# Small products of an attention kernel: one half a beat, or both halves every second beat

## The chip, the cores and the metric

One core of one Trainium2 chip runs the whole program. The metric is the device time of one execution in microseconds (us), lower is better; of several runs the median is given.

## What is computed

16 sequences of 512 rows by 128 features. Each row is normalized (xn). An attention block with 16 heads of width 8 attends to the sequence itself ("own"), and its output attends to two fixed past states of 256 rows each ("past"); a gate mixes the two. An FFN runs beside it, and the outcome is x + s * silu(ffn).

```python
xn = _layernorm(x)
q, k, v = split(xn @ Wq + bq), split(xn @ Wk + bk), split(xn @ Wv + bv)
ctx = einsum('bhst,bhtd->bhsd', softmax(einsum('bhsd,bhtd->bhst', q, k) * SCALE), v)
output = merge(ctx) @ Wo + bo
rq = split(output @ Wrq + brq); rk, rv = split(past @ Wrk + brk), split(past @ Wrv + brv)
rctx = einsum('pbhst,pbhtd->pbhsd', softmax(einsum('bhsd,pbhtd->pbhst', rq, rk) * SCALE), rv)
recursive = merge(rctx).mean(axis=0)
gate = sigmoid(concat([output, recursive]) @ Wg + bg)
s = output * (1 - gate) + recursive * gate
h = silu(xn @ (w_gate/127).T) * (xn @ (w_up/127).T)
return x + s * silu(h @ (w_down/127).T)
```

## The kernel before

**Tiles.** The scores of one attention of one sequence are 16 heads by 4 blocks of 128 queries: 64 tiles of 128 x 512. Each is computed twice by TensorE, with queries on the partitions into an MX bank, from which VectorE takes the row maxima (`take_maxima`, L979), and later with keys on the partitions into an SC bank, with the maxima already folded into the operands, from which ScalarE takes the exponentials into `probs` (`probabilities`, L869). MX and SC are rings of three PSUM banks each, so the tile three further on waits for VectorE, or for ScalarE. A maxima tile (L784) and a score tile (L806) use different halves of the TensorE array and run side by side: a **pair**.

**Beats.** A **beat** is four such pairs. The probabilities of one beat are weighed with the values in four products that also run side by side (L823, "the **values**" below), accumulated in the bank CT over 4 or 8 beats and then copied to U by ScalarE (L880). `weigh_values` of a beat stands in the next beat, behind its second pair, and waits for the fourth exponential of its own beat.

**Slots.** A **slot** is 16 beats: the exponentials of one attention beside the maxima of another, four beats ahead. In the steady part two slots make one sequence: the odd one takes the exponentials of "own" i, the even one those of "past" i-1. Slots are written out by hand as tables (`odd_slot`, `even_slot`, L151 to L174): `small` says which small task TensorE does in which beat, `pool` and `sync` are the lists that GpSimd and the DMA queue of SyncE work off in order.

**Small tasks.** All other products go through one bank Z: q, k, v, o, rq, gate, three blocks each of "ffn gate" and "ffn up", "ffn y", the transpose of xn, and four transposes of maxima ("max own 0" and so on), which go by DMA (L558) into the operands of the score tiles. The twelve kinds in `COLUMN_PARTS` come in two halves of 256 columns, each its own task at the end of its own beat; Z is filled again only when ScalarE or VectorE has taken the half before. ScalarE takes Z at the end of the same beat, behind its fourth exponential (a copy to `flat_q` and the like, L903 and L926, a tanh for "ffn gate", "ffn y" and the gate, L937 and L934, `values`, L919). For "ffn gate", "ffn up" and "ffn y" VectorE makes a step of its own (L1018, L1022, L1027) in the next beat, behind one reduce ("ffn up") or two.

Of the kernel before, what the change touches and what calls it, by code (L numbers as in the profile page):

```python
# [120 lines left out]
class Slot:  # L121

    def __init__(self, probs, maxima, small, pool, sync, inverses={}):
        self.probs, self.maxima, self.small = probs, maxima, small
        self.pool, self.sync, self.inverses = pool, sync, inverses

    def maxima_of(self, b):


        if self.probs is None:
            return (self.maxima, b) if self.maxima and b < BEATS - LAG else None
        if b < LAG:
            return self.probs, BEATS - LAG + b
        return (self.maxima, b - LAG) if self.maxima else None

# [24 lines left out]
def even_slot(i):  # L164

    small = {0: [("ffn up 3", i + 1)], 1: [("ffn gate 4", i + 1)], 2: [("ffn gate 5", i + 1)], 3: [("ffn up 4", i + 1)],
             4: [("ffn up 5", i + 1)], 5: [("max past 1", i - 1)], 6: [("ffn y 0", i + 1)], 7: [("o 0", i)],
             8: [("o 1", i)], 9: [("rq 0", i)], 10: [("rq 1", i)], 11: [("ffn y 1", i + 1)],
             12: [("max own 0", i + 1)], 13: [("v 0", i + 1)], 14: [("v 1", i + 1)]}
    pool = [("max past 1", i - 1), ("norm own", i), ("xn", i + 2), ("max own 0", i + 1), ("split rq", i)]  # L170
    sync = [("keep own 1", i), ("sums own", i), ("store out", i - 2), ("load late", i - 1), ("turn own", i), ("keep past 0", i - 1),
            ("max past 1", i - 1), ("keep past 1", i - 1), ("sums past 0", i - 1), ("turn past 0", i - 1),
            ("keep past 2", i - 1), ("max own 0", i + 1), ("stack rq", i), ("store g", i + 1)]
    return Slot(("past", i - 1), ("own", i + 1), small, pool, sync, {3: ("own", i), 11: ("past 0", i - 1)})  # L174


def numbered(*tasks):
# [126 lines left out]
def all_slots():  # L304
    steady = []
    for n in range(FIRST_PAIR, BATCH - 3):
        steady += [odd_slot(n), even_slot(n)]
    steady[0].sync.insert(3, ("store g", FIRST_PAIR))
    return first_slots() + steady + last_slots()


def build(nc, x, xT, past, weights, columns, rows, w_gate, w_up, w_down, out):
    with ExitStack() as ctx:
# [350 lines left out]
        def _(pe):  # L664
# [160 lines left out]
                                            stop=(beat % per == per - 1), skip_group_check=True)  # L825
                last.then_inc(beats_done, 1)

            def run(slots, before, pending, U_before):
                for k, slot in enumerate(slots):
                    E = slot.probs  # L830
                    for b in range(BEATS):
                        M = slot.maxima_of(b)
                        for j in range(QUAD):
                            if M:
                                maxima_tile(*M[0], stage(*M[0]), M[1], j)
                            if E:
                                score_tile(*E, stage(*E), b, j)
                            if j == (1 if M else 3) and pending:
                                kind, i, beat = pending
                                weigh_values(kind, i, stage(kind, i), beat, U_before)  # L840
                                per = BEATS // UROUNDS[kind]
                                if beat % per == per - 1:
                                    U_before = (kind, UROUNDS[kind] * i + (beat // per + 1))
                        for name, i in slot.small.get(b, ()):

                            small_task(name, i, None if before and before == part_before(name, i, slot.small[b]) else before)
                            before = (name, i)
                        if k < 2 and b in slot.small:
                            keep_busy(FILL if M else AFTER.get(order(slot.small[b][0][0])[0], 0))
                        elif k < 2 and M:  # L850
                            keep_busy(FILL)
                        pending = (*E, b) if E else None
# [2 lines left out]
            keep_busy(18)  # L855
            AFTER = {"xnT": 2, "q": 2, "k": 2, "v": 4, "past T": 2, "past k": 8}
            FILL = 5
            run(all_slots(), None, None, None)


        @block.scalar
        def _(act):
# [76 lines left out]
            def run(slots, pending):  # L939
                for slot in slots:  # L940
                    E = slot.probs
                    for b in range(BEATS):
                        if E:
                            for j in (0, 1):
                                probabilities(*E, stage(*E), b, j)
                        if pending:
                            kind, i, beat = pending
                            per = BEATS // UROUNDS[kind]
                            if beat % per == per - 1:
                                take_contexts(kind, i, stage(kind, i), beat)  # L950
                        if E:
                            for j in (2, 3):
                                probabilities(*E, stage(*E), b, j)
                        for name, i in slot.small.get(b, ()):
                            small_task(name, i, last_part(name, i, slot.small[b]))
                        pending = (*E, b) if E else None

# [303 lines left out]
```

## Time and profile before

| | us |
|---|---|
| runs (three): lowest, median, highest | 1522.11, 1525.8, 1527.08 |
| the profiled execution | 1524.13 |
| its span, first to last instruction | 1522.3 |
| TensorE busy (matmuls) | 1460.6 (96%) |
| VectorE busy | 1375.8 (90%) |
| ScalarE busy | 1260.8 (83%) |
| GpSimd busy | 622.7 (41%) |

The mean granted clock of TensorE is 0.997 of full speed. A matmul's end in the trace is modelled, so where an engine's work is put together below it goes by starts: from the start of one instruction to the start of the next.

### The profile page before, as it was taken

What the parts mean: (1) busy time and instruction counts of PE and PEld (TensorE: products, weight loads), DVE (VectorE), ACT (ScalarE), POOL (GpSimd) and SP (SyncE); (2) the same over time, 40 slices, a digit from 0 to 9 for tenths busy, and PEclk for the clock granted to TensorE, in tenths of its full rate; (3) what the DMA queues carried; (4) which work ended last, traced back from release to release, by engine and by line L of the source; (5) the groups of instructions that cost most, each with busy time, mean ns of one, the idle gap of its engine ahead of it and who ended that gap; (6) DMA issues with size and microseconds to landing.
All of it is one profiled execution on the core that took longest, in us unless ns stands there. A gap on an engine that the chain in (4) does not pass through costs nothing.

```text
span 1522.3 us, 28193 instructions
## 1 busy us (share of the span) xinstructions
PE 1460.6 (96%) x9680; PEld 433.2 (28%) x9680; DVE 1375.8 (90%) x2366; ACT 1260.8 (83%) x2587; POOL 622.7 (41%) x896
## 2 busy tenths in 40 slices
PE   7999999999999999999999999999999999999886
PEld 6522222222222222222222222222222222322222
DVE  7899999899999989999999999989999999999972
ACT  4488888888888888888888888888888889888886
POOL 5552405244444335444344445335444364311322
PEclk9999999999999999999999999999999999999998
DMA  6322433243424333252343424333252344213320
GB/s 143 72 50 67 108 90 85 82 92 85 105 69 106 91 89 76 81 105 79 94 100 85 93 68 109 89 87 81 79 111 76 94 97 109 59 38 86 86 75 30
DMA packets 128589, 130.09 MB, mean 85 GB/s; under 512 B 37057, under 2 KB 96577, under 8 KB 128449
## 3 DMA queue, kind: packets, MB, share of 16 engines
q1 hardware_dynamic: 128448, 128.31, 34.8%
q8 instruction: 78, 1.28, 0.3%
q14 instruction: 63, 0.51, 0.1%
HBM read 39.72 MB, written 34.01 MB: 48 GB/s over the span
## 4 chain that ended last, share of the span: by engine, by line
PE 72%; DVE 21%; ACT 3%; issue 2%; POOL 1%; DMA 0%; ACTq 0%; SPq 0%; DVEq 0%; POOLq 0%
PE CT L823 28%; PE MX L784 26%; DVE top_past L979 10%; DVE top_own L979 8%; PE Z L764 3%; PE Z L759 2%; ACT probs L869 2%; PE Z L761 1%; PE Z L756 1%; PE Z L750 1%; PE Z L752 1%; PE Z L736 1%; PE Z L739 1%; DVE hT L1022 1%; PE SC L806 1%
## 5 line engine op out<-in xcount | busy, mean ns | idle before, releaser
L869 ACT ACTIVATE probs<-SC 128x512 f32<-128x512 f32 x2024 | 1099.0, 604 | 171.3 <-PE SC L806 167.5
L979 DVE TENSOR_REDUCE top_own<-MX 128x1 f32<-128x512 f32 x1000 | 626.2, 683 | 63.3 <-PE MX L784 61.1
L979 DVE TENSOR_REDUCE top_past<-MX 128x2 f32<-128x512 f32 x1024 | 639.7, 684 | 38.1 <-PE MX L784 28.4
L784 PE MATMUL MX<-stack_k,stack_q 64*128 64x512 bf16 x1000 | 309.1, 382 | 12.1 <-DVE top_own L979 8.7
L806 PE MATMUL SC<-stack_q,stack_k 64*128 64x512 bf16 x1024 | 318.1, 382 | 0.3
L784 PE MATMUL MX<-stack_rk,stack_rq 64*128 64x512 bf16 x960 | 295.7, 382 | 9.6 <-DVE top_past L979 8.3
L806 PE MATMUL SC<-stack_rq,stack_rk 64*128 64x512 bf16 x960 | 300.0, 382 | 0.2
L823 PE MATMUL CT<-probs,past_values 128*32 128x512 f32 x2048 | 272.7, 605 | 7.6 <-ACT probs L869 4.8
L823 PE MATMUL CT<-probs,values 128*32 128x512 f32 x2048 | 272.7, 605 | 1.0
L784 PEld LDWEIGHTS MX<-stack_k,stack_q 64*128 64x128 bf16 x1000 | 61.0, 93 | 301.3 <-DVE top_own L979 273.3
L1127 POOL CAST top_parts_own<-top_own 128x32 bf16<-128x32 f32 x32 | 6.8, 212 | 339.5 <-DVE top_own L979 339.4
L784 PEld LDWEIGHTS MX<-stack_rk,stack_rq 64*128 64x128 bf16 x960 | 59.4, 93 | 298.3 <-DVE top_past L979 255.6
L1127 POOL CAST top_parts_past<-top_past 128x64 bf16<-128x64 f32 x32 | 7.6, 238 | 265.9 <-DVE top_past L979 265.9
L937 ACT ACTIVATE tanh_f<-Z 128x256 f32<-128x256 f32 x128 | 49.3, 389 | 39.4 <-PE Z L764 21.4
L761 PE MATMUL Z<-xnT,wffn 128*128 128x256 f32 x192 | 65.3, 424 | 3.8 <-DVE tanh_f L1018 2.0
L823 PEld LDWEIGHTS CT<-probs,past_values 128*32 128x32 f32 x2048 | 40.3, 108 | 100.1 <-ACT probs L869 80.7
L759 PE MATMUL Z<-xnT,wffn 128*128 128x256 f32 x192 | 65.5, 425 | 2.9 <-DVE hT L1022 0.6
L823 PEld LDWEIGHTS CT<-probs,values 128*32 128x32 f32 x2048 | 40.3, 108 | 98.5 <-ACT probs L869 79.0
L880 ACT ACTIVATE U<-CT 128x512 f32<-128x512 f32 x96 | 57.3, 597 | 12.5 <-PE CT L823 5.2
L806 PEld LDWEIGHTS SC<-stack_q,stack_k 64*128 64x128 bf16 x1024 | 64.4, 93 | 5.7 <-ACT probs L869 5.0
L806 PEld LDWEIGHTS SC<-stack_rq,stack_rk 64*128 64x128 bf16 x960 | 61.4, 93 | 5.5 <-ACT probs L869 4.7
L513 POOL TENSOR_TENSOR inv_past<-tanh_g,inv_past 128x512 f32<-128x512 f32 x15 | 19.2, 1277 | 100.2 <-ACT tanh_g L934 100.2
(148 smaller groups left out, 1425.9 us busy)
## 6 DMA issues: line engine op xcount, KB each, us to landing
u_d<-U SPq DMA_DIRECT2D x92, 256.0 KB, 3.2
stack_q<-parts_q SPq DMA_DIRECT2D x128, 128.0 KB, 3.2
stack_k<-parts_k SPq DMA_DIRECT2D x128, 128.0 KB, 3.3
stack_rq<-parts_rq SPq DMA_DIRECT2D x120, 128.0 KB, 3.3
ctx_past<-u_d SPq DMA_DIRECT2D x60, 128.0 KB
inv_past<-inv_d SPq DMA_DIRECT2D x60, 128.0 KB
x_in<-x SPq DMA_DIRECT2D x16, 256.0 KB, 3.6
g_d<-g_new SPq DMA_DIRECT2D x16, 256.0 KB, 3.7
```

Source lines behind the costliest of these rows:

```text
L513: ops.tensor_tensor(diff, tanh_g[:], diff, ALU.mult).then_inc(gated_steps, 1)
L736: last = nc.tensor.matmul(Zc, Wk, xnT[i % 2][:, columns], start=True, stop=True)
L759: last = nc.tensor.matmul(Zc, wffn[:, 0, n // 2 * 128:(n // 2 + 1) * 128], xnT[i % 2][:, columns], start=True, stop=True)
L761: last = nc.tensor.matmul(Zc, wffn[:, 1, n // 2 * 128:(n // 2 + 1) * 128], xnT[i % 2][:, columns], start=True, stop=True)
L764: last = nc.tensor.matmul(Zc, wffn[:, 2, b * 128:(b + 1) * 128], hT[:, b, columns], start=(b == 0), stop=(b == NB - 1))
L784: nc.tensor.matmul((MX[BANK[n]] if wide is None else (MX + SC)[wide])[:], qs[rows, pos, st * 128:(st + 1) * 128], ks[rows, pos, :], start= ...
L806: nc.tensor.matmul((SC[BANK[n]] if wide is None else all_banks[wide])[:], ks[rows, pos, st * 128:(st + 1) * 128], qs[rows, pos, :], start= ...
L823: last = nc.tensor.matmul(CT[32 * u:32 * u + 32, :], vals[:, st, (FIRST_HEAD if kind == "own" else PAST_HEAD)[group] + u, :], probs[:, bea ...
L869: nc.scalar.activation(probs[:, beat % PBUF, u, :], (SC[BANK[n]] if wide is None else all_banks[wide])[:], ACT.Exp, scale=SCALE).then_inc( ...
L880: nc.scalar.activation(U[:, n % 2, :], CT[:], ACT.Copy).then_inc(U_filled[kind], 1)
L937: nc.scalar.activation(tanh_f[:, columns], Zc, ACT.Tanh, scale=2.0 if kind == "ffn y" else 0.5).then_inc(tanh_done[kind], 1)
L979: nc.vector.tensor_reduce(top[kind][:, half, :, u % 2, c, st], (MX[BANK[n]] if maxima_bank(s, n) is None else (MX + SC)[maxima_bank(s, n)] ...
```

## The change

The 20 steady slots (sequences 3 to 12, an odd and an even slot each) get tables of their own. Both halves of a product stand in one odd beat, behind its first pair, and even beats have no small task; the transposes of maxima stay at the end of beats 5 and 13 ("max own 0" of the even slot moves from beat 12 to 13). The values of an even beat, which stood behind the second pair of the following odd beat, go to that beat's end; those of an odd beat stay behind the second pair of the even beat. ScalarE takes both halves between the third and the fourth exponential of the odd beat. VectorE's program is written as before: it makes its steps for a beat's products in the beat that follows, behind one reduce or two, so it now makes two at a time, in even beats. The lists of GpSimd and SyncE are the same. The first seven slots and the slots after sequence 12 keep their tables.

```diff
--- before.py
+++ after.py
@@ class Slot @@
-    def __init__(self, probs, maxima, small, pool, sync, inverses={}):
+    def __init__(self, probs, maxima, small, pool, sync, inverses={}, by_two=False):
         self.probs, self.maxima, self.small = probs, maxima, small
+        self.by_two = by_two
...
+def in_front(slot, b):
+    return [t for t in slot.small.get(b, ()) if slot.by_two and not t[0].startswith("max")]
+
+def at_end(slot, b):
+    return [t for t in slot.small.get(b, ()) if t not in in_front(slot, b)]
...
+def both_parts(i, name, n=0):
+    return [(f"{name} {2 * n}", i), (f"{name} {2 * n + 1}", i)]
+
+def odd_slot_by_two(i):
+    small = {1: [("xnT", i + 1)], 3: both_parts(i + 1, "q"), 5: both_parts(i + 1, "k") + [("max own 1", i)],
+             7: both_parts(i + 1, "ffn gate", 0), 9: both_parts(i + 1, "ffn up", 0), 11: both_parts(i + 1, "ffn gate", 1),
+             13: both_parts(i - 2, "gate") + [("max past 0", i - 1)], 15: both_parts(i + 1, "ffn up", 1)}
+    steady = odd_slot(i)
+    return Slot(steady.probs, steady.maxima, small, steady.pool, steady.sync, steady.inverses, True)
+
+def even_slot_by_two(i):
+    small = {1: both_parts(i + 1, "ffn gate", 2), 3: both_parts(i + 1, "ffn up", 2), 5: both_parts(i + 1, "v") + [("max past 1", i - 1)],
+             7: both_parts(i + 1, "ffn y"), 9: both_parts(i, "o"), 11: both_parts(i, "rq"), 13: [("max own 0", i + 1)]}
...
     for n in range(FIRST_PAIR, BATCH - 3):
-        steady += [odd_slot(n), even_slot(n)]
+        steady += [odd_slot_by_two(n), even_slot_by_two(n)]
...
@@ block.tensor, run @@
                             if E:
                                 score_tile(*E, stage(*E), b, j)
-                            if j == (1 if M else 3) and pending:
+                            if j == 0:
+                                small_tasks(slot, b, in_front(slot, b))
+                            if j == (1 if M and not (slot.by_two and b % 2) else 3) and pending:
                                 kind, i, beat = pending
                                 weigh_values(kind, i, stage(kind, i), beat, U_before)
...
-                        for name, i in slot.small.get(b, ()):
-
-                            small_task(name, i, None if before and before == part_before(name, i, slot.small[b]) else before)
-                            before = (name, i)
+                        small_tasks(slot, b, at_end(slot, b))
...
@@ block.scalar, run @@
                             for j in (2, 3):
                                 probabilities(*E, stage(*E), b, j)
-                        for name, i in slot.small.get(b, ()):
+                                if j == 2:
+                                    for name, i in in_front(slot, b):
+                                        small_task(name, i, last_part(name, i, slot.small[b]))
+                        for name, i in at_end(slot, b):
                             small_task(name, i, last_part(name, i, slot.small[b]))
```

`small_tasks` is the old loop over a beat's small tasks, and remembers the last one for the wait on Z.

TensorE in beats 3 to 5 of an odd slot, before: MX and SC are the pair's two tiles, CT the values, Z here a half of k.

```order
L823 MATMUL CT<-probs,values0 32x512 x4
L784 MATMUL MX1<-stack_k0,stack_q0 128x512
L806 MATMUL SC2<-stack_q0,stack_k0 128x512
L784 MATMUL MX2<-stack_k0,stack_q0 128x512
L806 MATMUL SC0<-stack_q0,stack_k0 128x512
L736 MATMUL Z<-xnT1,W 128x256
L784 MATMUL MX0<-stack_rk,stack_rq1 128x512
L806 MATMUL SC1<-stack_q0,stack_k0 128x512
L784 MATMUL MX1<-stack_rk,stack_rq1 128x512
L806 MATMUL SC2<-stack_q0,stack_k0 128x512
L823 MATMUL CT<-probs,values0 32x512 x4
L784 MATMUL MX2<-stack_rk,stack_rq1 128x512
```

The same place with the change:

```order
L768 MATMUL Z<-xnT1,W 128x256 x2
L816 MATMUL MX2<-stack_rk,stack_rq1 128x512
L838 MATMUL SC0<-stack_q0,stack_k0 128x512
L816 MATMUL MX0<-stack_rk,stack_rq1 128x512
L838 MATMUL SC1<-stack_q0,stack_k0 128x512
L816 MATMUL MX1<-stack_rk,stack_rq1 128x512
L838 MATMUL SC2<-stack_q0,stack_k0 128x512
L855 MATMUL CT<-probs,values0 32x512 x4
L776 MATMUL Z<-identb,top_parts_own 128x128
L816 MATMUL MX2<-stack_rk,stack_rq1 128x512
L838 MATMUL SC0<-stack_q0,stack_k0 128x512
L816 MATMUL MX0<-stack_rk,stack_rq1 128x512
```

Both halves (x2) stand behind the beat's first pair, three pairs follow, and the even beat's values and the transpose of maxima are at the end.

ScalarE there, before: `probs` are the exponentials, `flat_k` the copies of k's halves.

```order
L869 ACTIVATE probs<-SC2 128x512
L869 ACTIVATE probs<-SC0 128x512
L903 ACTIVATE flat_k<-Z,cols 128x256
L869 ACTIVATE probs<-SC1 128x512
L869 ACTIVATE probs<-SC2 128x512
L869 ACTIVATE probs<-SC0 128x512
L869 ACTIVATE probs<-SC1 128x512
L903 ACTIVATE flat_k<-Z,cols 128x256
L869 ACTIVATE probs<-SC2 128x512
L869 ACTIVATE probs<-SC0 128x512
```

And with the change:

```order
L909 ACTIVATE probs<-SC2 128x512
L909 ACTIVATE probs<-SC0 128x512
L909 ACTIVATE probs<-SC1 128x512
L943 ACTIVATE flat_k<-Z,cols 128x256 x2
L909 ACTIVATE probs<-SC2 128x512
L951 ACTIVATE topT_own<-Z 128x128
L909 ACTIVATE probs<-SC0 128x512
L909 ACTIVATE probs<-SC1 128x512
L909 ACTIVATE probs<-SC2 128x512
```

The two copies, which stood four exponentials apart, each behind a beat's fourth one, are together ahead of the fourth one of the odd beat.

VectorE at "ffn up" in an even slot, before: `hT` is its step for one half.

```order
L979 TENSOR_REDUCE top_past<-MX1 128x2
L979 TENSOR_REDUCE top_past<-MX2 128x2
L979 TENSOR_REDUCE top_past<-MX0 128x2
L1022 TENSOR_TENSOR hT<-tanh_f,Z 128x256
L979 TENSOR_REDUCE top_past<-MX1 128x2
L979 TENSOR_REDUCE top_past<-MX2 128x2
L979 TENSOR_REDUCE top_past<-MX0 128x2
L979 TENSOR_REDUCE top_past<-MX1 128x2
L979 TENSOR_REDUCE top_past<-MX2 128x2
```

And with the change:

```order
L1022 TENSOR_REDUCE top_past<-MX1 128x2
L1022 TENSOR_REDUCE top_past<-MX2 128x2
L1022 TENSOR_REDUCE top_past<-MX0 128x2
L1065 TENSOR_TENSOR hT<-tanh_f,Z 128x256 x2
L1022 TENSOR_REDUCE top_past<-MX1 128x2
L1022 TENSOR_REDUCE top_past<-MX2 128x2
L1022 TENSOR_REDUCE top_past<-MX0 128x2
L1022 TENSOR_REDUCE top_past<-MX1 128x2
L1022 TENSOR_REDUCE top_past<-MX2 128x2
```

Two steps stand in a row behind the beat's first reduce.

## Rows read from the trace of the kernel before

**Rows 1.** The page, part 1: busy us, share of the span, instructions.

```profile
PE 1460.6 (96%) x9680; PEld 433.2 (28%) x9680; DVE 1375.8 (90%) x2366; ACT 1260.8 (83%) x2587; POOL 622.7 (41%) x896
```

**Rows 2.** ScalarE's instructions on xnT, 240 to 1250 us: durations (ns), first and last start.

```profile
L897 ACT ACTIVATE xnT<-Z x11: 616/616/616, 291.0 to 1200.2; 128x512 f32<-128x512 f32 x11
```

**Rows 3.** The timeline (start us, us, instruction), TensorE in beats with halves of k.

```profile
751.58 1.07 PE L823 MATMUL CT<-probs,values 128*32 128x512 f32 x8
...
752.58 0.39 PE L784 MATMUL MX<-stack_k,stack_q 64*128 64x512 bf16 x1
...
752.80 0.38 PE L784 MATMUL MX<-stack_k,stack_q 64*128 64x512 bf16 x1
...
753.11 0.70 PE L736 MATMUL Z<-xnT,W 128*128 128x256 f32 x2
...
753.74 0.39 PE L784 MATMUL MX<-stack_rk,stack_rq 64*128 64x512 bf16 x1
...
754.28 1.07 PE L823 MATMUL CT<-probs,values 128*32 128x512 f32 x8
```

**Rows 4.** The timeline: VectorE, and maxima tiles that wait for it or release it.

```profile
700.32 0.41 DVE L1022 TENSOR_TENSOR hT<-tanh_f,Z 128x256 f32<-128x256 f32 x1
700.64 3.09 DVE L979 TENSOR_REDUCE top_past<-MX 128x2 f32<-128x512 f32 x5
...
702.60 0.39 PE L784 MATMUL MX<-stack_rk,stack_rq 64*128 64x512 bf16 x1 [0.21 <-DVE top_past L979]
...
703.65 0.41 DVE L1018 SCALAR_TENSOR_TENSOR tanh_f<-tanh_f,Z 128x256 f32<-128x256 f32 x1
...
703.91 0.39 PE L784 MATMUL MX<-stack_rk,stack_rq 64*128 64x512 bf16 x1
...
704.34 2.48 DVE L979 TENSOR_REDUCE top_past<-MX 128x2 f32<-128x512 f32 x4 [0.28 <-PE MX L784]
...
708.26 0.54 DVE L1032 RECIPROCAL sums_own<-sums_own 128x64 f32<-128x64 f32 x1
```

**Rows 5.** The timeline: a transpose of maxima, and values that wait for an exponential.

```profile
758.43 1.09 ACT L869 ACTIVATE probs<-SC 128x512 f32<-128x512 f32 x2 [0.27 <-PE SC L806]
...
758.51 0.23 PE L744 MATMUL Z<-identb,top_parts_own 128*128 128x128 bf16 x1
...
758.68 0.39 PE L784 MATMUL MX<-stack_rk,stack_rq 64*128 64x512 bf16 x1
...
759.57 1.06 PE L823 MATMUL CT<-probs,values 128*32 128x512 f32 x8
```

**Rows 6.** The timeline, TensorE: half of "ffn y", half of the gate, next pairs.

```profile
715.51 1.56 PE L764 MATMUL Z<-hT,wffn 128*128 128x256 f32 x6
...
717.00 0.39 PE L784 MATMUL MX<-stack_k,stack_q 64*128 64x512 bf16 x1
...
783.70 0.70 PE L756 MATMUL Z<-oT,W 128*128 128x256 f32 x2
...
784.76 0.39 PE L784 MATMUL MX<-stack_rk,stack_rq 64*128 64x512 bf16 x1
```

**Rows 7.** The timeline, ScalarE: exponentials, then a tanh or a copy, then exponentials.

```profile
704.37 1.08 ACT L869 ACTIVATE probs<-SC 128x512 f32<-128x512 f32 x2 [0.72 <-PE SC L806]
705.34 0.39 ACT L937 ACTIVATE tanh_f<-Z 128x256 f32<-128x256 f32 x1
...
751.30 0.48 ACT L903 ACTIVATE flat_q<-Z,cols 128x256 f32<-128x256 f32 x1
...
751.66 1.10 ACT L869 ACTIVATE probs<-SC 128x512 f32<-128x512 f32 x2
```

**Rows 8.** The timeline (SyncE's queue, next slot's first score) and the DMA issues.

```profile
782.10 1.34 SPq L558 DMA_DIRECT2D stack_rq<-topT_past  x2
...
787.47 0.39 PE L806 MATMUL SC<-stack_rq,stack_rk 64*128 64x512 bf16 x1
...
sums_past<-u_d SPq DMA_DIRECT2D x30, 32.0 KB, 2.1
```

More of the change, by code:

```diff
@@ L174, in even_slot @@
     return Slot(("past", i - 1), ("own", i + 1), small, pool, sync, {3: ("own", i), 11: ("past 0", i - 1)})
+def both_parts(i, name, n=0):
[9 more added lines that the diff above has]
+             7: both_parts(i + 1, "ffn y"), 9: both_parts(i, "o"), 11: both_parts(i, "rq"), 13: [("max own 0", i + 1)]}
+    steady = even_slot(i)
+    return Slot(steady.probs, steady.maxima, small, steady.pool, steady.sync, steady.inverses, True)
 def numbered(*tasks):
@@ L826, in weigh_values, with small_tasks, run @@
                 last.then_inc(beats_done, 1)
-            def run(slots, before, pending, U_before):
+            last_small = []
+            def small_tasks(slot, b, tasks):
+                for name, i in tasks:
+                    before = last_small[-1] if last_small else None
+                    small_task(name, i, None if before and before == part_before(name, i, slot.small[b]) else before)
+                    last_small.append((name, i))
+            def run(slots, pending, U_before):
                 for k, slot in enumerate(slots):
@@ L857, in _ @@
             FILL = 5
-            run(all_slots(), None, None, None)
+            run(all_slots(), None, None)
         @block.scalar
```

## The prediction, made before the changed kernel ran

> **What bounds the kernel now.** I read the page's busy shares first: TensorE 96%, VectorE 90%, ScalarE 83% [rows 1], too close together for shares to decide. So I read the timeline of TensorE from start to start. The copy of xnT stands once per sequence and starts at 291.0 and, ten sequences on, at 1200.2 [rows 2]: 90.92 us per sequence, over exactly the 20 slots that change (909.2 us). The other 614.9 us of the profiled execution's 1524.1 (its span is 1522.3) keep their order.
>
> In [rows 3] TensorE goes from a pair (maxima tile and score tile, which run side by side) to the next in 0.22 to 0.23, from a pair to a beat's values in 0.31, from the values to the next pair in 1.00, from a pair to a product in 0.31 and from half a product to the next pair in 0.63. A beat is 2.70 from values to values, with nothing waited for. Per sequence that is 32 x 1.00 for values, 32 x 0.31 and 31 x 0.31 for pairs with values or a product behind them, 65 x 0.225 for the other pairs, and 20.3 for products: 22 halves at 0.63, two of "ffn y" at 1.49 and two gates at 1.06 [rows 6], four transposes of maxima at 0.17 [rows 5], one of xn at about 0.6. Together 86.4, so TensorE waits 4.5 of 90.9. VectorE's reduces start 0.60 apart (five from 700.64 to 703.65), an FFN step adds 0.32 and a reciprocal at most 0.54 [rows 4]: 128 x 0.60 + 14 x 0.32 + 3 x 0.54 = 82.9. TensorE bounds, and VectorE stands 4% behind.
>
> **The change: what TensorE saves.** A second half right behind the first pays no change of shape: three products in a row take 1.49 [rows 6], so each further one takes (1.49 - 0.63) / 2 = 0.43, 0.20 less. 13 products: 2.6. Pairs with a product behind them fall from 31 to 14 (the transposes of maxima now stand behind values), and 17 x 0.085 is 1.4. The floor goes from 86.4 to about 82.3, 4.1 less.
>
> The order of [rows 1] puts TensorE first and [rows 3] leave it no idle time, so a cut in its work could come through whole. The Trainium skill (Perfetto Trace Analysis, Identifying the Most-Contended Engine) says as much: work on the engine with the highest occupancy is what improves a kernel, though it warns of TensorE's own share. By that rule the sum would end here, at 41 us less; by the rows of the next paragraphs it does not, and it stands among the rivals.
>
> **What it adds: the odd beat's values behind ScalarE's copies.** ScalarE now takes both copies of a product between the third and fourth exponential of the odd beat. Call that beat's pairs o0 (ahead of the product) to o3, the even beat's e0 to e3, and let o1 start at 0. TensorE's own way to the odd beat's values, behind e1, is 0.225 + 0.225 + 0.31 + 1.00 + 0.225 + 0.31 = 2.29. ScalarE's: an exponential begins 0.45 after its pair, the next 0.48 later, a copy 0.48 behind that (704.37 to 705.34) [rows 4, 7]; then both copies; then o3's exponential, 0.65 after whose start values may begin (in [rows 5] the second of two, started 758.91, lets them go at 759.57). That is 2.06 + copies. A q copy (0.48) holds the next exponential back 0.36, 0.12 less than it lasts, an FFN tanh (0.39) so 0.27 [rows 7]. So values wait 0.49 behind q, k, o and rq, 0.30 behind three "ffn gate" and "ffn y", some 0.45 behind gate and v (copies between these), 0.25 behind xnT (0.62, so 0.50 [rows 2]), and not behind "ffn up", which ScalarE does not touch: 1.95 + 1.2 + 0.9 + 0.25 = 4.3 per sequence. Before, a copy stood behind the fourth exponential, with two pairs to go before the values. The wait can't be covered: behind the values TensorE has 1.00 + 0.225 + 0.225 + 0.31 + product to the next o1, which ScalarE waits for. Two beats with q take 2.78 + 1.76 + 1.06 = 5.6, against 2 x 2.70 with k in [rows 3].
>
> **Transposes of maxima.** At three odd beats they stand behind a product put out 3 us before, whose second copy starts 1.77 after o1, lasts 0.48 [rows 7] and ends at 2.25; TensorE is there at 1.76. They lose about 0.5, of which 0.3 was to be waited for by the values anyway: 3 x 0.17 = 0.5. Transposes straight behind values stand nowhere in the trace; I take the 1.00 from values to a pair plus 0.17, which is nearest, and from above another 0.31 (a change of shape, as from a pair) at four places, 1.2 per sequence; a gain below 1.00 is left out, since the values' own columns fill it.
>
> **VectorE in pairs.** Both FFN steps now come in the even beat, behind one reduce for "ffn up", two for "ffn gate" and "ffn y". A pair may start 0.75 after the reduce three tiles back (702.60 against the third of the five reduces from 700.64), a reduce 0.43 after its pair [rows 4]. For "ffn up": reduces of o1, o2, o3 at 0.42, 1.02, 1.62, e0 at 2.22, steps at 2.85 and 3.17, e1 at 3.5. The next o0 uses e1's bank: not before 4.25, where TensorE wanted 3.75. Two beats take 5.6 or more rather than 5.1; three of these with one reciprocal among them cost 3 x 0.55 + 0.54 = 2.2. Behind two reduces the steps hold no one up: 0.
>
> **The end of the even slot** (beats 13 to 16) now has no product, and 8 reduces (4.80) outlast TensorE's 4.0 to 4.1. Two pairs between values are also too few: e2 comes 0.225 + 0.31 + 1.00 = 1.54 behind e0, 1.20 of it reduces, so VectorE idles 0.33. Above the floor lie, per pair of beats: 11 and 12 by 0.4 (VectorE, late from the wait behind rq, holds the next o1 by e2's bank until 4.94 rather than 4.5), 13 and 14 by 1.25 (5.35 for 4.1), 15 and 16 by 0.85 (4.8 for 4.0), xn's beats by 0.3: 2.8.
>
> Sum: 82.3 + 4.3 + 0.5 + 2.2 + 2.8 = 92.1 per sequence against 90.9; x 10 is +12 us, to 1536 against the profiled 1524.1 and **1538** against the median of the runs shown (1525.8, on which I put it). The terms overlap least sure in the last two; if VectorE alone set those beats, without its own idling, they would fall from 5.0 to 3.0 and the sequence to 90.1.
>
> Of what else moves: "max own 0" is transposed a beat later, as late as "max past 0" already was. That one's DMAs are issued from 782.10 to 783.44 and land 2.1 later (as the sums of the same size do), against the first score at 787.47 [rows 8]: two us of room, of which at most 0.5 goes. "stack rq" behind it on SP waits for GpSimd's split in any case. Gate is ready earlier for GpSimd and o later than its input: nothing. What values hand to U keeps its place.
>
> **Rivals.** *VectorE sets the pace and the new waits lie inside its time.* This is the one on the other side. It holds if the even beats' steps and the product's gap never empty VectorE's three banks. For it: its 82.9 already is more than TensorE's new 82.3, and a bank's 0.75 + 0.43 lies under the 1.80 of three reduces. Against it: the gap from o0 to o1 is now 0.31 + 1.06 = 1.37, and with 1.18 more that is 2.55, over 1.80. It decides where ScalarE's wait is under VectorE's own work (FFN beats), not where no step is due. Price: 90.1 per sequence, 1518.
>
> *The full saving arrives*: waits stay at 4.5 on a floor of 82.3, so 86.8 per sequence, 41 less: 1485. For it: nothing idles in [rows 3]. Against it: the order of ScalarE's copies, which no other work hides.
>
> *Half and half*: the copies cost 4.0 and the last two terms 4.0 together: 82.3 + 4.0 + 0.5 + 4.0 = 90.8, no change, 1525.
>
> *The slot's first score waits for its maxima*: if transposes lose 2.5 in place of 0.5, each of 20 slots stands some 1 us: +20 on the forecast, 1558. Against it: the two us of room.
>
> **How the numbers follow.** About 0.3% (4.6 us) is what a measurement of this kernel can tell from no change. The forecast, 1538 with 1531 to 1546 around it (the sum's terms are good to some 0.7 per sequence, with the transposes' upper bound to 1.2): 0.62. Slot starts, 1558: 0.09. Slower together: 0.71. Half and half, 1522 to 1530: 0.14, the same. VectorE's pace, 1518 (1513 to 1521): 0.11, and the full saving, 1485: 0.04, faster: 0.15. From 1518 to 1550 lie the forecast, no change, half of VectorE's case: 0.81.
>
> **What would show it.** In the profile after: odd beats' values released by ScalarE's exponentials, 0.65 behind the fourth one's start, in nearly every odd beat with copies, some 0.5 behind q; two beats with k at 5.9 (with its transposes), with rq at 5.6 to 6.0; products 1.06 for both halves; the pair ahead of a product released by a reduce behind "ffn up". TensorE's summed start-to-start work should fall by 4 per sequence and its waits double. The forecast is wrong if the values start 0.31 behind e1, or if the starts of xnT's copy come less than 90.9 apart.

## The result, and the profile after

The changed kernel takes 1542.09 us (median; 1538.96 to 1544.22), the kernel before 1524.79 beside it: a ratio of 1.0115, 95% interval 1.0102 to 1.0128. The forecast was 1538 in 1518 to 1550. The length of a steady sequence, from the first score of an odd slot to that of the next odd slot, went from 90.93 to 92.70: 17.7 us over the ten that change, so nearly all of the difference lies where the order changed.

The page after, part 1 (busy us, share of the span, instructions), answers to [rows 1]; below it the chain of work that ended last, by engine, and the copies of xnT, which answer to [rows 2]:

```profile
PE 1433.6 (93%) x9680; PEld 451.2 (29%) x9680; DVE 1376.5 (89%) x2366; ACT 1258.7 (82%) x2587; POOL 620.8 (40%) x896
...
PE 56%; DVE 26%; ACT 13%; issue 4%; POOL 1%; DMA 0%; ACTq 0%; SPq 0%; POOLq 0%; DVEq 0%
...
L937 ACT ACTIVATE xnT<-Z x11: 618/658/658, 294.8 to 1220.4; 128x512 f32<-128x512 f32 x11
```

In the kernel before, the chain was:

```profile
PE 72%; DVE 21%; ACT 3%; issue 2%; POOL 1%; DMA 0%; ACTq 0%; SPq 0%; DVEq 0%; POOLq 0%
```

TensorE is busy for 27 us less than before, and the program is 17 us longer: the work was saved, and the time went into waiting. In the chain ScalarE's share went from 3% to 13% and VectorE's from 21% to 26%. (The eleventh copy of xnT stands in the first unchanged slot, 1.4 earlier in it than the others in theirs, so the row gives 92.56 where the slots give 92.70.)

Who waits, from 290 to 1200 us: first what TensorE waits for in the kernel before, then after (sum in us, times, longest).

```profile
PE MX L784 <- DVE top_own L979: 7.5, 30, 0.3
PE MX L784 <- DVE top_past L979: 2.1, 10, 0.2
```

```profile
PE MX L816 <- DVE top_own L1022: 16.5, 59, 0.6
PE CT L855 <- ACT probs L909: 16.4, 58, 0.3
PE MX L816 <- DVE top_past L1022: 8.2, 30, 0.3
PE Z L776 <- ACT tanh_g L974: 6.0, 10, 0.6
PE Z L776 <- ACT values L959: 5.5, 10, 0.6
PE Z L776 <- ACT flat_k L943: 4.7, 10, 0.5
```

Two kinds of wait are new: values (CT) for an exponential, and the transposes of maxima (Z, L776) for a copy. The third, maxima tiles for VectorE, went from 9.6 to 24.7.

The timeline after (start us, us, instruction) in the two beats with q answers to [rows 3, 7]:

```profile
761.50 1.13 PE L766 MATMUL Z<-xnT,W 128*128 128x256 f32 x4
...
762.57 0.39 PE L816 MATMUL MX<-stack_k,stack_q 64*128 64x512 bf16 x1
...
763.44 1.06 PE L855 MATMUL CT<-probs,values 128*32 128x512 f32 x8
764.00 0.84 ACT L943 ACTIVATE flat_q<-Z,cols 128x256 f32<-128x256 f32 x2
...
764.66 0.38 PE L816 MATMUL MX<-stack_rk,stack_rq 64*128 64x512 bf16 x1
...
764.71 1.59 ACT L909 ACTIVATE probs<-SC 128x512 f32<-128x512 f32 x3
...
765.38 1.06 PE L855 MATMUL CT<-probs,values 128*32 128x512 f32 x8 [0.33 <-ACT probs L909]
```

Both halves take 761.50 to 762.57, 1.07, as worked out (1.06). ScalarE's two copies start at 764.00, the fourth exponential behind them at 764.71, and the odd beat's values at 765.38, 0.67 behind its start.

A pair of beats from its odd beat's start, in the slots as the trace has them (mean of ten, in the last row of nine, since the tenth runs into an unchanged slot; "max": with transposes of maxima; the columns right of "after" belong to the experiments):

```
             after  copies_first  copies_last  steps_two  first_two_ring
odd   xnT     5.48      5.48         5.48        5.48         5.22
slot  q       5.62      5.34         5.34        5.62         5.34
      k, max  5.91      5.31         6.40        5.91         5.32
      gate0   5.45      5.22         5.22        5.45         5.22
      up0     5.78      6.00         6.00        5.31         5.54
      gate1   5.46      5.11         5.10        5.65         5.54
      gate of the mix, max
              6.83      6.72         7.59        6.99         6.45
      up1     5.68      5.68         5.68        5.22         5.22
even  gate2   5.51      5.51         5.51        5.80         5.54
slot  up2     6.00      6.00         6.00        5.38         5.64
      v, max  5.95      5.35         6.44        6.35         5.96
      y       7.18      6.83         6.82        7.18         6.83
      o       5.62      5.58         5.58        5.62         5.58
      rq      5.62      5.34         5.34        5.62         5.34
      max     5.38      5.32         5.26        5.38         5.31
      none    5.22      5.22         5.22        5.22         5.22
sum          92.70     90.00        93.00       92.20        89.28
```

### The profile page after: what moved, and what is told of

Read it like the earlier page. It is cut to its first block, busy times and chain, and to the rows that moved or that the text cites. A ratio compares the mean times of both kernels' runs of the same rounds, so it can differ in the third digit from the quotient of the medians.

```text
span 1542.4 us, 28073 instructions
## 1 busy us (share of the span) xinstructions
PE 1433.6 (93%) x9680; PEld 451.2 (29%) x9680; DVE 1376.5 (89%) x2366; ACT 1258.7 (82%) x2587; POOL 620.8 (40%) x896
## 4 chain that ended last, share of the span: by engine, by line
PE 56%; DVE 26%; ACT 13%; issue 4%; POOL 1%; DMA 0%; ACTq 0%; SPq 0%; POOLq 0%; DVEq 0%
PE CT L855 20%; PE MX L816 18%; DVE top_past L1022 15%; ACT probs L909 8%; DVE top_own L1022 7%; PE Z L796 3%; PE Z L791 2%; PE SC L838 2%; DVE hT L1065 1%; PE Z L788 1%; PE Z L782 1%; PE Z L784 1%; PE Z L768 1%; PE Z L766 1%; PE Z L771 1%
## 5 line engine op out<-in xcount | busy, mean ns | idle before, releaser
L909 ACT ACTIVATE probs<-SC 128x512 f32<-128x512 f32 x2024 | 1086.4, 607 | 202.4 <-PE SC L838 197.6
L838 PE MATMUL SC<-stack_q,stack_k 64*128 64x512 bf16 x1024 | 311.1, 382 | 0.2
L816 PE MATMUL MX<-stack_rk,stack_rq 64*128 64x512 bf16 x960 | 290.0, 382 | 15.2 <-DVE top_past L1022 14.3
L838 PE MATMUL SC<-stack_rq,stack_rk 64*128 64x512 bf16 x960 | 294.1, 382 | 0.2
L816 PEld LDWEIGHTS MX<-stack_k,stack_q 64*128 64x128 bf16 x1000 | 66.4, 94 | 317.8 <-DVE top_own L1022 261.8
L816 PEld LDWEIGHTS MX<-stack_rk,stack_rq 64*128 64x128 bf16 x960 | 63.2, 94 | 302.2 <-DVE top_past L1022 252.1
L838 PEld LDWEIGHTS SC<-stack_q,stack_k 64*128 64x128 bf16 x1024 | 68.3, 94 | 9.0 <-ACT probs L909 1.9
L977 ACT ACTIVATE tanh_f<-Z 128x256 f32<-128x256 f32 x128 | 45.0, 395 | 30.1 <-PE Z L791 20.6
L793 PE MATMUL Z<-xnT,wffn 128*128 128x256 f32 x192 | 57.8, 411 | 2.5 <-DVE tanh_f L1061 1.9
L791 PE MATMUL Z<-xnT,wffn 128*128 128x256 f32 x192 | 57.9, 411 | 1.8 <-DVE hT L1065 0.6
L1244 POOL TENSOR_TENSOR inv_own<-ctx_own,inv_own 128x512 f32<-128x512 f32 x16 | 20.3, 1272 | 68.0 <-DMA inv_own<-inv_d 68.0
```

What stands on the lines that cost most here:

```text
L791: last = nc.tensor.matmul(Zc, wffn[:, 0, n // 2 * 128:(n // 2 + 1) * 128], xnT[i % 2][:, columns], start=True, stop=True)
L793: last = nc.tensor.matmul(Zc, wffn[:, 1, n // 2 * 128:(n // 2 + 1) * 128], xnT[i % 2][:, columns], start=True, stop=True)
L816: nc.tensor.matmul((MX[BANK[n]] if wide is None else (MX + SC)[wide])[:], qs[rows, pos, st * 128:(st + 1) * 128], ks[rows, pos, :], start= ...
L838: nc.tensor.matmul((SC[BANK[n]] if wide is None else all_banks[wide])[:], ks[rows, pos, st * 128:(st + 1) * 128], qs[rows, pos, :], start= ...
L909: nc.scalar.activation(probs[:, beat % PBUF, u, :], (SC[BANK[n]] if wide is None else all_banks[wide])[:], ACT.Exp, scale=SCALE).then_inc( ...
L977: nc.scalar.activation(tanh_f[:, columns], Zc, ACT.Tanh, scale=2.0 if kind == "ffn y" else 0.5).then_inc(tanh_done[kind], 1)
```

## The experiments

All ratios are to the kernel before, timed on the same chip beside each group.

**copies_first**: ScalarE's copies stand ahead of the odd beat's second exponential instead of the fourth.

```diff
                             for j in (0, 1):
                                 probabilities(*E, stage(*E), b, j)
+                                if j == 0:
+                                    for name, i in in_front(slot, b):
+                                        small_task(name, i, last_part(name, i, slot.small[b]))
...
                             for j in (2, 3):
                                 probabilities(*E, stage(*E), b, j)
-                                if j == 2:
-                                    for name, i in in_front(slot, b):
-                                        small_task(name, i, last_part(name, i, slot.small[b]))
```

> The changed kernel with one thing moved: ScalarE takes both copies of a product ahead of the odd beat's second exponential instead of ahead of its fourth. TensorE's and VectorE's order is that of the changed kernel. Theory (ScalarE's copies ahead of o3's exponential hold up the odd beat's values): the copies can start when the product is done, some 0.11 after o1, in a stretch in which ScalarE otherwise waits for o1's scores (0.45). With q that puts o3's exponential at 0.11 + 0.72 + 2 x 0.48 = 1.8 and the values at 2.45 in place of 2.78, with an FFN tanh below TensorE's own 2.29; the transposes of maxima find Z empty. Saved per sequence: 0.32 behind q, o and rq, 0.65 behind k, gate and v (with transposes), 0.3 behind ffn y and 0.2 behind xn: 3.4, of which VectorE gives back some 0.7 where it is then the slower one. 10 x 2.7 = 27 us less than the changed kernel's 1542: 1515 (1509 to 1522), under the kernel before. Rival (the time is lost because TensorE's pairs come in bunches and leave VectorE without tiles, which ScalarE's order does not alter): 1537 to 1542.

1516.08 us, ratio 0.9937 (0.992 to 0.9953): as expected, and faster than the kernel before. Its timeline in the two beats with q and the next odd beat:

```profile
746.94 0.84 ACT L943 ACTIVATE flat_q<-Z,cols 128x256 f32<-128x256 f32 x2
...
747.67 2.58 ACT L909 ACTIVATE probs<-SC 128x512 f32<-128x512 f32 x5
...
749.29 1.06 PE L855 MATMUL CT<-probs,values 128*32 128x512 f32 x8
...
752.28 0.84 ACT L943 ACTIVATE flat_k<-Z,cols 128x256 f32<-128x256 f32 x2
...
753.98 0.23 PE L776 MATMUL Z<-identb,top_parts_own 128*128 128x128 bf16 x1
```

The copies run while TensorE makes the odd beat's pairs; neither the values at 749.29 nor the transpose at 753.98 waits. In the waits of 290 to 1190 us both new kinds are gone, and VectorE's are left as they were (14.6 and 8.2 against 16.5 and 8.2):

```profile
PE MX L816 <- DVE top_own L1022: 14.6, 60, 0.4
PE MX L816 <- DVE top_past L1022: 8.2, 30, 0.3
```

**copies_last**: the copies stand behind the fourth exponential.

```diff
                                 probabilities(*E, stage(*E), b, j)
-                                if j == 2:
+                                if j == 3:
                                     for name, i in in_front(slot, b):
```

> The changed kernel with both copies behind the odd beat's fourth exponential. Theory: the values no longer wait (o3's exponential at 1.41, values at 2.06, TensorE is there at 2.29): 0.49 less behind q, o and rq, 0.3 behind ffn y, 0.25 behind xn. But Z is emptied 0.5 later, and the three transposes of maxima wait for that, 0.45 each more. Behind ffn gate VectorE's eight reduces and two steps (5.46) set the time already. Net 0.7 per sequence less: 1535 (1529 to 1540). Rival (bunched pairs): 1542 or a little over it.

1544.57 us, ratio 1.0126 (1.0111 to 1.0141): a miss. The values no longer wait, and the pairs with q and rq fall to 5.34 as in copies_first, but the transposes of maxima go through the same bank Z and stand behind the even beat's values; the waits say where it went:

```profile
PE Z L776 <- ACT flat_k L943: 10.8, 10, 1.1
PE Z L776 <- ACT tanh_g L974: 10.8, 10, 1.1
PE Z L776 <- ACT values L959: 9.4, 9, 1.0
```

31 us in place of 16. The three pairs with transposes lengthen by 0.49, 0.76 and 0.49, more than the others give back. A copy behind the fourth exponential is late for Z, one ahead of it is late for the values; ahead of the second it is neither. Ahead of the third was not tried.

**steps_two**: VectorE makes its "ffn up" steps behind two reduces of the even beat instead of one.

```diff
-                        after = (2 if any(order(name)[0] in ("ffn gate", "ffn y") for name, _ in late) else 1)
+                        after = (2 if slot.by_two or any(order(name)[0] in ("ffn gate", "ffn y") for name, _ in late) else 1)
```

> The changed kernel with VectorE's two steps for ffn up behind two reduces of the even beat, as for ffn gate, instead of one. Theory: e1's reduce is then not held up, its bank is free when TensorE comes to the next o0, and the two beats take VectorE's own 5.46 instead of 5.7: three times 0.2 to 0.5 per sequence, 0.9 in all: 1533 (1529 to 1538). If ffn up's place costs nothing: 1542.

1538.06 us, ratio 1.008 (1.0065 to 1.0095), about half of the 9 us that were expected. The three pairs with "ffn up" fall by 0.47, 0.46 and 0.62, 1.55 in all, and the pairs behind them rise by 0.19, 0.29 and 0.40 and the gate's by 0.16: two thirds come back one pair later. What they waited for was VectorE's amount of work, more than the place of the steps.

**values_mid**: only the products move; the even beat's values go back behind the odd beat's second pair.

```diff
-                            if j == (1 if M and not (slot.by_two and b % 2) else 3) and pending:
+                            if j == (1 if M else 3) and pending:
```

> The changed kernel with the even beat's values put back behind the odd beat's second pair (o1) instead of its end: only the products' move is left. Theory: o2 and o3 come 1.31 later, at 1.31 and 1.53, and with them the exponentials: o2's at 1.76, the copies behind it, o3's at 2.96 with q (2.24 with ffn up), the odd beat's values at 3.6 (2.9) in place of 2.78 (2.29). Some 0.6 to 0.8 in each pair of beats with a product, 9 per sequence: 1630 (1590 to 1650). Rival (bunched pairs starve VectorE): the pairs are spaced more evenly, 1 + 2 + 2 + 2 instead of 3 + 2 + 3, and the time falls or stays: 1525 to 1542.

1651.28 us, ratio 1.0822 (1.0805 to 1.0838), 103.5 per sequence: just above the expected range, and the rival is out. Where v is due, the transposes wait 1.27 for its copies, since ScalarE has them late behind the exponential at 876.87:

```profile
876.87 0.60 ACT L909 ACTIVATE probs<-SC 128x512 f32<-128x512 f32 x1 [0.72 <-PE SC L838]
877.37 0.78 ACT L959 ACTIVATE values<-Z 128x128 f32<-128x128 f32 x4
...
878.29 0.27 PE L776 MATMUL Z<-identb,top_parts_past 128*128 128x128 bf16 x2 [1.27 <-ACT values L959]
```

VectorE's waits for maxima tiles are 151 us from 290 to 1200, where they are 76 after:

```profile
DVE top_own L1022 <- PE MX L816: 75.9, 121, 1.7
DVE top_past L1022 <- PE MX L816: 75.1, 126, 0.8
```

So the second half of the change, the move of the values, is what makes the first one bearable: without it, product and values both lie between o0 and o2.

**first_two**: the edits of copies_first and steps_two together.

> Both repairs together: ScalarE's copies of a product ahead of the odd beat's second exponential, and VectorE's 'ffn up' steps behind two reduces. If the two waits are separate terms, their gains add: copies ahead of the second exponential alone gave 1516 against 1542, steps behind two reduces alone 4 us, so 1512 (1509 to 1514), with the pair of beats that holds the first and the second 'ffn up' falling from 6.0 to about 5.4. Rival: with the copies out of the way VectorE's own pace is what is left, and then the later step only moves the wait to the next beat's reduces: 1515 to 1518, the pair of beats behind 'ffn up' longer by what 'ffn up' gains.

1514.17 us, ratio 0.9922 (0.9908 to 0.9937). By the time it lies between the two, by the pairs the rival is right: those with "ffn up" give 1.54 (5.54, 5.22 and 5.38 against 6.00, 5.68 and 6.00), and the second and third "ffn gate" and v take 1.33 back (5.54, 5.80 and 5.96 against 5.11, 5.51 and 5.35).

**first_two_ring, after_ring, before_ring**: first_two, the changed kernel and the kernel before, each with another order of the banks. Since 64 tiles don't divide by three, two tiles of a slot take the second oldest bank of their ring, and wait for the tile two back instead of three (the exception). One order serves both rings, so the edit moves the exception among the maxima tiles (MX, which wait for a reduce) and among the score tiles (SC, which wait for an exponential); the expectations speak of the maxima tiles alone:

```diff
-SECOND_OLDEST = (57, 59)
+SECOND_OLDEST = (56, 58)
```

> As the run above, and the two maxima tiles of a slot that take the second oldest bank (they wait for the reduce two tiles back instead of three) are tiles 56 and 58 instead of 57 and 59, so that both stand behind a beat's values, which give the reduce one more microsecond. If the xnT beats lose their 0.27 to that exception (5.48 measured, 5.21 worked out), they fall to 5.2 and the time by about 3 to 4 us more: 1508 (1505 to 1511). Rival: VectorE is as late there without the exception, because it still stands behind the end of the slot: no change from the run above.

> The changed kernel with the second-oldest tiles 56 and 58 instead of 57 and 59 and nothing else. If the xnT beats' 5.48 and the longer end of the even slot come from the exception: 0.27 to 0.4 less per sequence, 1539 (1537 to 1540), xnT's two beats 5.2. Rival, VectorE late at a slot's start whatever bank is taken: 1542, xnT's two beats 5.4 or more.

> The kernel before with the second-oldest tiles 56 and 58 instead of 57 and 59. There the third beat of both slots takes 3.09 against 2.70 for a beat with nothing waited for. If the exception is the cause, it falls to about 2.7 and the time to 1519 (1517 to 1522). Rival, VectorE is late from the slot's last beats (they hold eight reduces and a transpose) and the 0.39 only moves to another beat: 1525.

1501.69 us, ratio 0.9845 (0.9831 to 0.986); 1532.84, ratio 1.0046 (1.0029 to 1.0063); 1507.45, ratio 0.9881 (0.9866 to 0.9895). In the two versions of the change the xnT beats fall to 5.22 as expected, and a sequence falls by 0.52, 0.33 and 1.16. All three gains are 6 to 7 us larger than ten times that because the exception stands in the unchanged slots as well, which the expectations forgot (in the three traces those slots together are 8.0, 8.5 and 5.1 shorter). So all three are misses; in first_two_ring and before_ring the score tiles, below, are a second cause. In the kernel before, the third beat of a slot had the wait of a maxima tile, and has it no more (TensorE, before and then before_ring):

```profile
747.96 0.39 PE L784 MATMUL MX<-stack_k,stack_q 64*128 64x512 bf16 x1
...
748.56 0.39 PE L784 MATMUL MX<-stack_k,stack_q 64*128 64x512 bf16 x1 [0.21 <-DVE top_own L979]
```

```profile
741.74 0.39 PE L784 MATMUL MX<-stack_k,stack_q 64*128 64x512 bf16 x1
...
741.97 0.38 PE L784 MATMUL MX<-stack_k,stack_q 64*128 64x512 bf16 x1
```

0.60 between the pairs became 0.23. That is not the whole gain. In the 15th beat of the odd slot it is the score tile that waited, for the exponential two tiles back (started at 781.2); the maxima tile of its pair had started 0.40 earlier (before and then before_ring):

```profile
781.45 0.39 PE L784 MATMUL MX<-stack_rk,stack_rq 64*128 64x512 bf16 x1
781.85 0.39 PE L806 MATMUL SC<-stack_q,stack_k 64*128 64x512 bf16 x1
```

```profile
774.84 0.39 PE L784 MATMUL MX<-stack_rk,stack_rq 64*128 64x512 bf16 x1
774.98 0.38 PE L806 MATMUL SC<-stack_q,stack_k 64*128 64x512 bf16 x1
```

By pairs of beats, before_ring gains 0.65 per sequence where the maxima tiles had the exception (beats 1 and 2 of both slots, counted from 0 as in the tables) and 0.47 where the score tiles had it (beats 13 and 14); first_two_ring gains 0.28 in the odd slot's beats 13 and 14. What the exception still costs at its new place was not taken apart. With the new order the change costs more: 92.37 against 89.77 per sequence, 2.6 where it was 1.8.

**copies_first_ring**: copies_first with the banks' new order.

> Copies ahead of the odd beat's second exponential, and the second-oldest tiles 56 and 58; the 'ffn up' steps stay behind one reduce. The move of the tiles took 12.5 us from the version with later steps, in the unchanged slots at both ends too, so 1504 (1502 to 1505) here, with the later steps worth about 2. Rival: the later steps only paid because the exception was there, 1501 or less.

1503.47 us, ratio 0.9851 (0.9836 to 0.9865). As expected; by the time first_two_ring is not told apart from it (their intervals overlap), by the traces a sequence is 89.41 here and 89.28 there.

**before_up2, repaired_up2, after_up2**: before_ring, first_two_ring and the changed kernel with one more instruction of VectorE ahead of each "ffn up" step. Its result is read by no one; the wait only keeps two writes to `spare` in order (the lines that make `spare` and `twice_done` are left out here).

```diff
+                    if twice:
+                        dve.wait_ge(twice_done, len(twice))
+                    twice.append(name)
+                    nc.vector.tensor_reduce(spare[:], Z[:, columns], AX_X, ALU.max).then_inc(twice_done, 1)
                     nc.vector.tensor_tensor(hT[:, n // 2, columns], tanh_f[:, columns], Z[:, columns], ALU.mult).then_inc(emptied[kind], 1)
```

> The kernel before with tiles 56 and 58 (1507.4), and in front of each 'ffn up' step VectorE also takes the row maxima of the same 256 columns of the product, which nobody reads: one more instruction of some 0.3 to 0.4, six per sequence, 2.1. If VectorE has room in these beats, because there TensorE sets the pace and each step has a beat to itself, at most a third is paid: 0 to 0.7 per sequence, 1507 to 1516. Rival, VectorE sets the pace already here: all of it, 1529 or more.

> The version with copies ahead of the second exponential, steps behind two reduces and tiles 56 and 58 (1501.7), with the same additional row maxima. If what is left above TensorE's own work in the pairs of beats with FFN steps is VectorE's eight reduces and two steps (8 x 0.60 + 2 x 0.32 = 5.44, measured 5.54), each pair with 'ffn up' grows by the whole of both instructions, 0.6 to 0.8, 2 per sequence: 1521 to 1526. Rival, TensorE or ScalarE still sets these pairs: under 0.3 each, 1510 or less.

> The changed kernel (1542) with the same additional row maxima. If the pair of beats with 'ffn up' is longer because the steps stand between the first and the second half of a beat's reduces and the next pair's bank waits for them, each pair grows by the whole of both instructions, 0.6 to 0.8: 1561 to 1566. Rival, the pair waits for something else (the product, the copies) and the steps lie beside it: under 0.3 each, 1550 or less.

1534.70 us, ratio 1.0058 (1.0043 to 1.0073); 1529.98, ratio 1.0028 (1.0018 to 1.0037); 1571.07, ratio 1.0293 (1.0278 to 1.0309). Against the kernels that they were made from that is 27, 28 and 29 us; a sequence grows by 2.0 in each. The instruction takes 0.33 from start to start and there are six of them: 2.0. **In the steady slots all of it is paid in all three orders, in the kernel before too**, where a third at most had been expected. (The other two lie above their expected ranges, which counted ten sequences; over the program 96 instructions add 32 us, of which 27 to 29 are paid.) The timeline of VectorE in before_up2, which answers to [rows 4], and in repaired_up2:

```profile
798.43 0.41 DVE L1027 TENSOR_REDUCE spare<-Z 128x1 f32<-128x256 f32 x1
798.76 0.41 DVE L1028 TENSOR_TENSOR hT<-tanh_f,Z 128x256 f32<-128x256 f32 x1
799.09 2.48 DVE L981 TENSOR_REDUCE top_past<-MX 128x2 f32<-128x512 f32 x4
801.48 0.41 DVE L1027 TENSOR_REDUCE spare<-Z 128x1 f32<-128x256 f32 x1
```

```profile
790.06 4.98 DVE L1024 TENSOR_REDUCE top_past<-MX 128x2 f32<-128x512 f32 x8 [0.25 <-PE MX L818]
794.95 0.41 DVE L1070 TENSOR_REDUCE spare<-Z 128x1 f32<-128x256 f32 x1
795.28 0.41 DVE L1071 TENSOR_TENSOR hT<-tanh_f,Z 128x256 f32<-128x256 f32 x1
...
796.27 4.97 DVE L1024 TENSOR_REDUCE top_past<-MX 128x2 f32<-128x512 f32 x8
801.15 0.74 DVE L1063 SCALAR_TENSOR_TENSOR tanh_f<-tanh_f,Z 128x256 f32<-128x256 f32 x2
801.81 3.67 DVE L1024 TENSOR_REDUCE top_past<-MX 128x2 f32<-128x512 f32 x6
```

No idle time stands between these instructions, in either. VectorE's own waits for maxima tiles, from 290 to 1200 us, also stayed as they were: 46.8 us in before_ring and 46.7 in before_up2, 45.1 and 44.5 in the repaired pair, 75.8 and 74.8 in the changed one. The added instructions went into none of its idle time. They also hold Z longer: in repaired_up2 TensorE's products wait 26.7 for an "ffn up" step to free Z, in first_two_ring 6.8, so there a part of the length is paid by way of the bank.

## Why the prediction held, step by step

**The direction and the size held**: 92.1 per sequence worked out, 92.70 measured; 1538 forecast, 1542.09 measured. That the sum came so close is in part luck: the waits for ScalarE were put too high and those for VectorE too low, as the next paragraphs show. The full saving (1485) did not arrive. The section of the Trainium skill that the prediction weighed (Perfetto Trace Analysis, Identifying the Most-Contended Engine) says to optimize the engine with the highest occupancy first. Here its work was cut (TensorE busy 27 us less) and the kernel got 17 us slower, so the trace does not bear it out for this order.

**TensorE's saving**: shown. 1.06 for both halves was right, and the starts in [rows 3] and after agree. Put together by starts over all steady slots, with the prediction's 0.225 from pair to pair, TensorE's own steps take 86.3 per sequence before and 82.3 after (86.4 and 82.3 said), and its waits go from 4.6 to 10.4 (4.5 and 9.8 said).

**The odd beat's values behind the copies** (4.3 per sequence): the mechanism is shown. Behind q the values started at 765.38 where TensorE alone would have had them at 764.66 + 0.31 = 764.97, so 0.41 late (0.49 said), and the two beats with q took 5.62 (5.6 said); moving the copies alone took the wait away. The size was too large: over a sequence the 32 steps from a pair to the values take 12.2 where 32 x 0.31 is 9.9, so 2.3 were lost and not 4.3. And the term was taken against TensorE's floor of 5.1: undoing it together with the transposes' wait gave 2.7 per sequence, not 4.8. By the waits that are left, what lay below was VectorE; the pairs with q, k, v and rq went to 5.31 to 5.35, and the one with the first "ffn up" rose from 5.78 to 6.00.

**The transposes** wait 0.47 at k, 0.55 at v and 0.60 at the gate, where 0.5 was said for each; that held. But the sum has only 0.5 per sequence for them, on the ground that the values would have waited for most of it anyway, and they lost 1.8 (the four steps from values to a transpose take 5.8 where 4 x 1.00 is 4.0). The two terms of ScalarE's copies together are 4.1, where 4.8 was said. That the copies' place decides the transposes' wait too was not seen until copies_last.

**"ffn up" steps**: pairs of 5.78, 5.68 and 6.00 where 5.6 or more was said. The size held; the cause was told too narrowly. It was put on e1's bank, and steps_two frees that, but two thirds come back (0.5 per sequence is left of a term of 2.2, 0.54 of which was for a reciprocal), since VectorE has more to do there than the pair of beats lasts.

**The end of the even slot**: 13 and 14 took 5.38 (5.35 said), 15 and 16 5.22, where 4.80 was said. This term was too small. The rows after, VectorE:

```profile
841.65 1.29 DVE L1022 TENSOR_REDUCE top_own<-MX 128x1 f32<-128x512 f32 x2 [0.17 <-PE MX L816]
...
843.19 4.97 DVE L1022 TENSOR_REDUCE top_own<-MX 128x1 f32<-128x512 f32 x8 [0.24 <-PE MX L816]
...
848.40 4.98 DVE L1022 TENSOR_REDUCE top_own<-MX 128x1 f32<-128x512 f32 x8 [0.24 <-PE MX L816]
```

Eight reduces, and then 0.24 in which VectorE has none, because only two pairs stand between two values: 843.19 to 848.40 is 5.21. The prediction had found that idle time (0.33) and then left it out for beats 15 and 16. The same two lengths, 4.97 and 0.24, make 5.22 the least of nearly all pairs in the table; the odd xnT beats had the bank exception's 0.26 on top (5.48, and 5.22 without it).

**"TensorE bounds, and VectorE stands 4% behind"** is the step that failed. The sums (86.4 and 82.9) stand as sums, but three banks carry no more than three reduces from one beat to the next, so an engine that has room in one beat can't use it in another. (That it is the number of banks is argued; no run has more of them.) From pair to pair, where the waits for VectorE fall, TensorE lost 6.0 per sequence; the two terms for VectorE were 5.0 together. A view of the kernel before agrees, the busy time by stretches (us, then busy time and instructions of PE, PEld, DVE, ACT and POOL, granted clock, DMA share, GB/s):

```profile
761.00:774.00 13.00, 12.87 (x88) 3.31 (x86) 13.00 (x24) 11.51 (x24) 10.42 (x8) 1.00 0.51 91
774.00:787.00 13.00, 12.81 (x85) 3.77 (x82) 11.40 (x20) 10.38 (x22) 2.53 (x6) 1.00 0.47 100
788.00:803.00 15.00, 14.71 (x100) 3.80 (x98) 14.72 (x29) 12.96 (x26) 3.74 (x7) 1.00 0.30 94
803.00:833.00 30.00, 29.53 (x201) 9.07 (x197) 27.09 (x46) 25.36 (x56) 16.27 (x29) 1.00 0.28 75
```

VectorE (DVE, the third) is busy for 13.00 of 13.00 and 14.72 of 15.00 in the two stretches with four and six FFN steps, for 11.40 of 13.00 and 27.09 of 30.00 in the others, which have two and three. It set the pace in the FFN beats before the change too, as before_up2 then showed. There TensorE's 0.20 per product had nowhere to go, and in the others VectorE's 5.22 is about the floor. So the first rival, VectorE's pace at 90.1 per sequence and 1518, was not the outcome of this change, but it is about what was left when the copies' waits were taken away: 90.00 and 1516.08. That is the number alone: its 90.1 was worked out with the 4.8 for ScalarE's copies still in it. The best version has 89.28 per sequence, 0.49 below before_ring's 89.77: that is what is left of the 4.1 by which TensorE's work was worked out to fall. What another spread of the FFN steps would bring was not tried.

**The other rivals.** Half and half was not the outcome. Nor do slots' first scores wait for their maxima: none of the waits listed after 290 us is one of a score tile.

## What to carry over

Two engines that are a few per cent apart, with a ring of a few buffers between them, can take turns as the bound: compare them stage by stage, and expect a saving on one to end at the other's work in that stage. When work is bunched, place every reader of the shared bank anew: between two waits (the values' and the transposes') there was a place for ScalarE's copies that met neither, two exponentials earlier than the change put them. A cheap way to see who sets the pace in a stage is to add an instruction that nobody reads: if its whole length is paid, that engine has no room there, whatever its share of busy time says. Look as well at what the instruction holds meanwhile, here the bank Z.

## What was not expected of the hardware

An engine that is 91% busy (VectorE in before_ring) had no room for 0.33 more in the beats where it was added: in the steady slots the whole 2.0 per sequence was paid. And which two of a slot's 64 tiles take the second oldest bank, in the rings of both MX and SC, is worth 18 us, 1.2% of the kernel before.
